# Two-layer decoder on 8 cores: the order in which output and Toeplitz weights are loaded, and the order of output products and convolutions

### What does this kernel compute?

```python
# first attention: 16 heads of 128
q, k, v = (x @ w_qkv) split into heads
probs = softmax(q @ k.T / sqrt(128))
x = layernorm(x + (probs @ v over heads) @ w_o)

# first convolution: 16 heads of 8 channels of the context c
kv  = c_i * c_j                       # 8 x 8 pairs for each head
y   = causal_conv(kv, ssm_kernel[h]) + kv * D[h]
out = sum_i y_ij * x_i                # x gates the result
x   = layernorm(x + out)

# first experts: 32 experts, 4 taken
x = layernorm(x + sum_e w_e * (up_e(x) * silu(gate_e(x))) @ down_e)
```

### Which lines change?

The output weights of groups 1 and 2 are queued ahead of the Toeplitz weights. The Toeplitz weights are loaded in two halves of eight heads, the first before the output weights of group 3 and the second after them, each with a semaphore of its own; GpSimd waits for each half where it needs it. On TensorE the output product of group 2 and the key weights of group 3 now stand ahead of the first part of the convolution, and the third part of the convolution, of which half stood before the transpose of x and half after it, stands after it as a whole.

```diff
@@ -220,7 +220,8 @@
         k0_in, v0_in = ([sem(f"{n}{i}") for i in range(2)] for n in ("k0_in", "v0_in"))
         qk_in, v_in = ([None] + [sem(f"{n}_in{g}") for g in range(1, NG)] for n in ("qk", "v"))
         wo0_in = [sem(f"wo0_in{g}") for g in range(NG)]
-        toep0_in, toep1_in, wres_in, wq1_in = (sem(n) for n in ("toep0_in", "toep1_in", "wres_in", "wq1_in"))
+        toep0_in = [sem(f"toep0_in{i}") for i in range(2)]
+        toep1_in, wres_in, wq1_in = (sem(n) for n in ("toep1_in", "wres_in", "wq1_in"))
         moe_in = [sem(f"moe_in{n}") for n in range(NM)]
         down0_in = [sem(f"down0_in{j}") for j in range(2)]
         gu1_in, wd1_in, ad1_in, low1_in, bd1_in = (sem(n) for n in ("gu1_in", "wd1_in", "ad1_in", "low1_in", "bd1_in"))
@@ -286,6 +287,10 @@
                 sp.dma_start(ring[:, g * QKV:g * QKV + QK_COLS], w_attn0[g, :, 0:QK_COLS]).then_inc(qk_in[g], 16)
                 sp.dma_start(ring[:, g * QKV + QK_COLS:(g + 1) * QKV], w_attn0[g, :, QK_COLS:QKV]).then_inc(v_in[g], 16)
 
+            def load_toep(half):
+                heads = slice(half * CH // 2, (half + 1) * CH // 2)
+                sp.dma_start(toep[:, heads, :], toep0[:, heads, :]).then_inc(toep0_in[half], 16)
+
             sp.dma_start(ring[:, QKV:QKV + HG * DK * P], w_attn0[1, :, 0:HG * DK * P]).then_inc(q1_in, 16)
             sp.dma_start(ring[:, QKV + HG * DK * P:QKV + QK_COLS], w_attn0[1, :, HG * DK * P:QK_COLS]).then_inc(qk_in[1], 16)
             sp.dma_start(ring[:, QKV + QK_COLS:2 * QKV], w_attn0[1, :, QK_COLS:QKV]).then_inc(v_in[1], 16)
@@ -296,9 +301,11 @@
             for g in range(NG):
                 if g == 1:
                     qk_then_v(3)
-                    sp.dma_start(toep[:], toep0).then_inc(toep0_in, 16)
+                if g == 3:
+                    load_toep(0)
                 heads = slice(g * HG, (g + 1) * HG)
                 sp.dma_start(wo0[:, heads, :], w_out0[:, heads, :]).then_inc(wo0_in[g], 16)
+            load_toep(1)
             sp.dma_start(wres[:], w_res).then_inc(wres_in, 16)
             for n in range(NM):
 
@@ -409,8 +416,9 @@
                 pool.tensor_tensor(heads_of(n), ident.unsqueeze(1).broadcast_to([P, CB, P]), weights, ALU.mult)\
                     .then_inc(diag_done, 1)
 
-            pool.wait_ge(toep0_in, 16)
             for n in range(NC):
+                if n % (NC // 2) == 0:
+                    pool.wait_ge(toep0_in[2 * n // NC], 16)
                 pool.wait_ge(diag_done, n + 1)
                 near = toep[:, n * CB:(n + 1) * CB, 0:P]
                 pool.tensor_tensor(near, near, heads_of(n), ALU.add).then_inc(skip_in_toep, 1)
@@ -964,14 +972,13 @@
             project(3, (2,))
             scores(3)
             attn_out(1)
+            attn_out(2)
+            key_weights(3)
             conv0(0)
-            key_weights(3)
-            attn_out(2)
             attn_out(3)
             conv0(1)
-            conv0_half(2, 0)
             turn(0)
-            conv0_half(2, 1).then_inc(conv0_done, 1)
+            conv0(2)
             conv0(3)
             begin_with_x(3, 1)
 
```

### What does the profiler show before the change?

How to read it: one execution, slowest core, us unless ns; L and a number is a source line. 1 busy time by engine, 2 the same in 40 slices (tenths; PEclk the granted TensorE clock), 3 DMA queues, 4 the chain that set the end, 5 groups by cost and what they waited for, 6 DMA issues and landing times.

```text
span 153.1 us, 2724 instructions; the slowest of 8 cores (147.8 to 153.1 us)
## 1 busy us (share of the span) xinstructions
PE 138.6 (91%) x1076; PEld 122.2 (80%) x1076; DVE 76.3 (50%) x186; ACT 67.3 (44%) x134; POOL 36.7 (24%) x39
## 2 busy tenths in 40 slices
PE   7969999997299997999999999979998999999990
PEld 7869999997289985899999976834776575999980
DVE  1003424414004586779757744479936865435513
ACT  3012442331703681997284453467971100932710
POOL 0000029900920499190000000097000600000000
PEclk9999999999879999999999999999999999999999
DMA  4799999999999999999999997100000000000001
GB/s 117 171 302 327 328 271 279 345 335 241 307 353 323 337 309 346 332 307 318 335 350 328 324 354 296 50 0 0 4 0 0 4 2 0 4 0 0 0 0 34
DMA packets 6747, 29.61 MB, mean 193 GB/s; under 512 B 720, under 2 KB 2256, under 8 KB 5584
## 3 DMA queue, kind: packets, MB, share of 16 engines
q1 hardware_dynamic: 6464, 29.32, 59.3%
q10 hardware_dynamic: 272, 0.13, 0.3%
HBM read 29.32 MB, written 0.13 MB: 192 GB/s over the span
## 4 chain that ended last, share of the span: by engine, by line
PE 61%; DMA 16%; SPq 10%; DVE 6%; ACT 3%; issue 2%; DVEq 0%
DMA wo<-w_out 16%; PE bank L1046 6%; PE bank L893 4%; PE bank L937 4%; PE bank L1007 4%; PE bank L1011 4%; PE bank L1014 4%; PE bank L1189 4%; PE bank L1240 4%; PE bank L1237 3%; PE bank L903 3%; PE bank L1104 2%; PE bank L905 2%; PE bank L1246 2%; SPq L287 2%
## 5 line engine op out<-in xcount | busy, mean ns | idle before, releaser
L864 PE MATMUL bank<-xT,ring 128*128 128x128 f32 x192 | 24.2, 285 | 1.7 <-DMA ring<-w_attn 1.7
L864 PEld LDWEIGHTS bank<-xT,ring 128*128 128x128 f32 x192 | 23.3, 199 | 2.1 <-DMA ring<-w_attn 1.9
L452 ACT ACT_TABLE_LOAD x10 | 12.8, 1283 | 1.4 <-PEq L1366 1.2
L893 PE MATMUL bank<-wo,work 128*128 128x256 f32 x32 | 8.9, 434 | 3.6 <-DMA wo<-w_out 3.6
L893 PEld LDWEIGHTS bank<-wo,work 128*128 128x128 f32 x32 | 6.9, 223 | 4.9 <-issue 3.8
L720 DVE SCALAR_TENSOR_TENSOR work<-bank,rw,work 128x96 f32<-128x96 f32 x32 | 7.9, 309 | 5.1 <-issue 2.6
L503 ACT ACTIVATE rounded<-ring 128x1536 fp32r<-128x1536 f32 x4 | 5.9, 1483 | 9.4 <-DMA ring<-w_moe 9.4
L937 PE MATMUL bank<-cst 128*128 128x256 f32 x40 | 10.1, 382 | 0.0
L631 DVE COPY work<-bank 128x512 f32<-128x512 f32 x4 | 2.8, 692 | 14.0 <-PE bank L864 14.0
L339 POOL TENSOR_TENSOR conv<-cT 128x256 f32<-128x256 f32 x8 | 4.6, 605 | 21.4 <-DMA cT<-ctx_t 21.4
L457 ACT ACTIVATE sd<-mv,eps 128x1 f32<-128x1 f32 x6 | 1.8, 294 | 17.8 <-DVE mv L613 17.7
(11 more groups left out here) (178 smaller groups left out, 324.0 us busy)
## 6 DMA issues: line engine op xcount, KB each, us to landing
ring<-w_moe SPq DMA_DIRECT2D x8, 768.0 KB, 28.3
toep<-toep SPq DMA_DIRECT2D x2, 2048.0 KB, 27.1
down<-w_down SPq DMA_DIRECT2D x2, 1536.0 KB, 31.3
ring<-w_attn SPq DMA_DIRECT2D x5, 512.0 KB, 10.9
ring<-w_attn SPq DMA_DIRECT2D x2, 1024.0 KB, 15.8
wo<-w_out SPq DMA_DIRECT2D x4, 512.0 KB, 24.8
wo<-w_gu SPq DMA_DIRECT2D x1, 1536.0 KB, 34.7
wq<-w_attn SPq DMA_DIRECT2D x1, 1344.0 KB, 34.1
```

The source lines that it names most:

```text
L452: act.activation(spare[:, loads[0]:loads[0] + 1], eps[:], function)
L864: ins = pe.matmul(bank[:, w, h * S:(h + 1) * S], wqkv[:, g, w, h, k, :], xT[:, k, :], start=(k == 0), stop=(k == DK - 1))
L893: ins = pe.matmul(bank[:, 5, 0:D], VTc[:, g % 2, h * S:(h + 1) * S], wo0[:, HG * g + h, :], start=False, stop=(g == NG - 1 and h == HG - 1 ...
```

### How long did it take before?

| | |
|---|---|
| median of 3 runs | 154.17 us |
| lowest run | 154.14 us |
| profiled execution | 154.94 us, span of its slowest core 153.1 us |
| spans of the 8 cores | 147.8 to 153.1 us |
| PE busy | 138.6 us (91%) |
| DVE, ACT, POOL busy | 76.3, 67.3, 36.7 us |
| DMA | 29.61 MB, mean 193 GB/s |

### What happened to the run time?

Change in run time: +2.5%.

| | before | after |
|---|---|---|
| median, same chip | 154.94 us (10 runs) | 158.66 us (10 runs) |
| ratio | | 1.0253, interval 1.0222 to 1.0285 |
| profiled execution | 154.94 us, span 153.1 us | 159.32 us, span 157.5 us |

The changed kernel is slower, by 2.5% or 3.7 us. Some executions of either kernel are disturbed on one die, and the ratio leaves those out.

The account below looks back on a forecast made before the run. The prediction took the norm, held behind the second expert block's landing on a busy DMA, as the bound; 0.2 us for order and about 1.6 for the lower clock made the kernel 1.8 us later, 155.9 us, range 154.0 to 157.6.

Parts of the forecast that it names:

- The wait for output weights goes away: End of first layer's attention: 3.63 us TensorE wait and 1.6 us of lower clock behind it go, 5.2 us there.
- The norm does not move, because it stands behind the rounding of an expert block that lands near 50 us: Before the transpose of x: ScalarE's deviation stays behind the second expert block's rounding, at 51.36; first half of xN at 52.25.
- The new order costs 0.2 us at full clock: Behind the transpose: two whole convolutions instead of one and a half end at 56.15, 0.2 us later than before.
- The lower clock adds about the 1.6 us that it cost before: Transpose and convolutions behind TensorE's wait from 47.1 to 52.25: the lower clock returns and adds about 1.6 us.
- The rival named in the prediction: Behind the transpose: lower clock lasts through both convolutions, adding 3.9 us, 158.3 in all; chance 0.12 for slower by over 2%.
- The expert block stays at 49.79: Second block of expert weights: DMA busy 0.98 to 0.99, same bytes ahead of it, so it still lands at 49.79.

### Why was the prediction wrong: the price of the lower clock, and the latest core?

The prediction was 155.9 us in a range of 154.0 to 157.6, and 0.12 for slower by over 2%. Measured: 158.66 us, 2.5% slower. Of the distance of 2.8 us, 0.8 lies in the base: the forecast added 1.8 us to the 154.2 us of three executions, and ten had a median of 154.94. The rise was 3.7 us where 1.8 was forecast. The main cause is that the time saved in front of the norm became a longer wait for the norm, and the whole third convolution, moved behind that wait, ran with the fourth at half clock. On the slowest core the transpose and the two convolutions (the third and fourth of four) took 7.09 us; 2.85 us was what the same stretch took before, with one and a half convolutions.

- **The wait for output weights goes away: right.** It stood at 3.63 us on the slowest core and is 0.3 us at most. The last output product ends 3.6 us earlier (46.9 against 50.5) where 5.2 were counted; the rest is that on this core the attention came to that place 1.5 us later.
- **The norm does not move, because it stands behind the rounding of an expert block that lands near 50 us: right in the outcome, and half of the reason.** In the changed kernel the block landed at 50.89 and the deviation, ScalarE's step of the norm, started at 52.28, before at 49.79 and 51.36. The prediction left out that VectorE does work on the first expert block (49.86 to 51.62) before the statistics of the norm, which were ready only at 52.17, and that before the change the deviation waited last for these statistics and not for the rounding (ready at 51.32, rounding over by 51.28). With both put behind the norm the deviation waited only for its own input and the wait before the transpose was gone, but the moved work delayed the experts and the kernel took 160.64 us.
- **The new order costs 0.2 us at full clock: nearly right.** From the deviation's start to the last convolution, cores at full clock took 5.0 us with whole convolutions and 4.1 with the split. Set against the 4.59 us of the slowest core before, where half a convolution delayed the transpose, that is 0.4 us.
- **"The lower clock adds about the 1.6 us that it cost before": the step that failed.** It cost 3.1 us on the slowest core (7.09 against the 4.01 of cores at full clock). The 1.6 us had been read from a stretch of 3.3 us at low clock. This time the clock stayed at 0.50 from about 53.3 to 60, over both convolutions. A wait alone does not give its price: three cores that waited 4.5 to 4.9 us lost 2.0 to 3.1. The rival named in the prediction, the lower clock through both convolutions at 3.9 us and 158.3 in all, is what happened in kind, and it had been given too small a chance; that its time came so near is in part luck, since the clock gave 3.1 us and the later norm the rest.
- **The expert block stays at 49.79: off by 1.1 us on the slowest core.** The kernel's time is that of the core on which everything comes latest, and which core that is changes from run to run. Second blocks were read at 44.6 to 50.0 us over the cores before and at 46.6 to 50.9 after. With the new queue and the old order the latest was 50.6. On a single core the landing differed more between the two executions (core 6: 49.79 and 46.90; core 7: 44.63 and 50.89). Whether the queue shifts it is not settled.

The sum with these sizes: the deviation 0.9 us later, 0.4 for the order and 3.1 for the clock make 4.4 us, the difference of the two spans. The medians differ by 3.7.

With the third convolution split around the transpose again and all else as changed, the kernel took 156.67 us beside 156.19 for the kernel before and 158.09 for the changed one, all on one other chip: the place of half a convolution accounts for most of the loss, as far as twelve, thirteen and four executions can tell. With the new queue and the old order it was 0.5% slower than before (0.0 to 1.1%). That the lost clock follows from the wait is shown by the stretches: six filler matmuls that fitted into the wait left the clock at 1.00, and two cores took 5.0 us from deviation to last convolution instead of 6.6 and 7.7. With no fillers, ten of eleven waits for the norm of 1.8 us or more had the clock of 0.50 behind them; with fillers in them, none of four had. No kernel shows it in its total time, because fillers of a fixed length were too long for the other cores, and the kernels with them took 158.6 and 159.3 us. How the 3.7 us divide between clock and order is thus read from traces, and not from a timed run on the first chip.

On the clock, the Trainium skill, "TensorE: Matmul & The Clock Gate", Part 1 (The HAM clock gate), has TensorE at 1.2 GHz after idleness and at 2.4 GHz when busy; the rows of 0.50 behind the waits agree, though two waits, of 2.38 and 3.67 us, had no such row behind them.

### What carries over to other kernels?

Before a wait is removed, look for what the work behind it will wait for next. Here the norm was held by the program order of two other engines and by a transfer, so the saved time became idle time of TensorE in a worse place, with more work behind it. Keep work that depends on nothing, such as half a convolution, in front of such a wait: it fills the gap and keeps the clock. Price a lost clock by the work that stands behind the wait, up to all of it, on the latest core, and not by what an earlier wait happened to cost.

### What did the runs show of the hardware?

- The price of a wait depends on when in it the clock falls. It fell about 2 us before the end of a 4.93 us wait on one core and just at the end of a 4.50 us wait on another; the work behind them took 5.97 and 7.09 us. A wait of 2.38 us in one run brought no fall, waits of 1.80 to 2.86 in others did. In the trace of the kernel before, two cores waited 3.63 and 3.67 us for the same output weights; the eight matmuls behind took 3.38 us at 0.50 on one (core 6) and 1.96 us at 1.00 on the other (core 3, TensorE):

```profile
40.90 1.96 PE L893 MATMUL bank<-wo,work 128*128 128x256 f32 x8 [3.67 <-DMA wo<-w_out]
```

- On the two chips of the experiments TensorE was granted 0.81 through much of the attention (on core 0 of the changed kernel from 17 to 34 us and from 39 to 54), while the first traces of the kernel before and the changed one never show 0.81. The kernel before took nearly the same time all the same (154.9 against 154.6 and 156.2 us); that the slower matmuls ran into waits is a likely reason, not a shown one, as no trace of that kernel was kept on the two chips. The Trainium skill, "TensorE: Matmul & The Clock Gate", Part 1, tells of a peak-current limit that sets a die to 13/16 when three of its cores run dense matmuls; 0.81 agrees with it in size, but the first two traces, with all eight cores at the same work, show 1.00 and 0.50 only.
- A cast of 128x256 on VectorE that takes 0.29 us in the changed kernel took 2.87 beside a subtraction on GpSimd that ran from 61.7 to 65.1 us, and ended 0.1 us behind it; on all eight cores it was 2.87 or 2.88. The Trainium skill, "SBUF — State Buffer", section "SBUF: two separate sides", has VectorE and GpSimd lock a shared pair of ports for a whole instruction; the row agrees.
